# A decoder layer with eight experts: every row through its two chosen experts alone, in scattered tiles of 256 rows, with the maximum and exponential passes of two batches side by side

**Trace summary.** The page is one execution under the profiler, slowest core; times in us unless marked ns, Lnnn a source line. Parts: engine busy times, 40 slices in busy tenths (PEclk is TensorE's granted clock), DMA queues, the critical chain, the costliest instruction groups (busy, mean ns, idle before and its releaser), DMA issues.

```text
span 1043.4 us, 20687 instructions
## 1 busy us (share of the span) xinstructions
PE 846.9 (81%) x7864; PEld 657.2 (63%) x7864; DVE 685.8 (66%) x1598; ACT 644.2 (62%) x1121; POOL 452.7 (43%) x461
## 2 busy tenths in 40 slices
PE   3575788897878889887888988788897978888876
PEld 2252566766667676766667676666666666665765
DVE  2555676849576684958668494866858486675643
ACT  2253767566676747667675766667675666756753
POOL 3020453625363362626345262634536254551744
PEclk9696999899999999999999999999999989999999
DMA  5210100001010100101010010101001010100110
GB/s 106 65 42 10 41 11 22 27 10 47 12 41 16 42 7 10 47 11 41 16 41 8 10 47 10 47 11 41 15 2 46 11 47 10 42 11 2 48 46 6
DMA packets 23203, 29.39 MB, mean 28 GB/s; under 512 B 2233, under 2 KB 20033, under 8 KB 21057
## 3 DMA queue, kind: packets, MB, share of 16 engines
q1 hardware_dynamic: 23104, 28.07, 8.7%
HBM read 25.04 MB, written 2.23 MB: 26 GB/s over the span
## 4 chain that ended last, share of the span: by engine, by line
PE 43%; DVE 39%; ACT 7%; issue 7%; DMA 1%; POOL 1%; SPq 1%; DVEq 0%; POOLq 0%; ACTq 0%
PE U L1171 11%; DVE nmx L670 9%; PE R L981 6%; PE Y L995 5%; PE U L1158 3%; DVE acc L846 2%; PE Y L1158 2%; DVE xqs L311 2%; DVE kxs L317 2%; ACT L551 2%; DVE kxs L319 2%; DVE xqs L763 2%; PE R L925 2%; PE U L908 2%; DVE xqs L309 2%
## 5 line engine op out<-in xcount | busy, mean ns | idle before, releaser
L458 POOL TENSOR_TENSOR h_lo<-h_full,h_hi 128x512 fp32r<-128x512 f32 x256 | 330.3, 1308 | 168.2 <-ACT h_hi L591 166.8
L517 ACT ACTIVATE probs<-R 128x1024 f32<-128x1024 f32 x128 | 131.0, 1026 | 78.2 <-PE R L981 78.1
L670 DVE TENSOR_REDUCE nmx<-R 128x4 f32<-128x1024 f32 x128 | 152.3, 1214 | 12.1 <-PE R L954 12.1
L590 ACT ACTIVATE h_full<-Y 128x512 f32<-128x512 f32 x144 | 86.4, 600 | 103.3 <-PE Y L1158 102.9
L1171 PE MATMUL U<-h_hi,w_parts 128*128 128x256 f32 x896 | 139.6, 300 | 3.2 <-DVE prod L843 2.4
L1171 PEld LDWEIGHTS U<-h_hi,w_parts 128*128 128x128 f32 x896 | 119.0, 198 | 17.7 <-issue 16.2
L843 DVE TENSOR_TENSOR prod<-U,cw_bc 128x256 f32<-128x256 f32 x112 | 47.2, 422 | 95.9 <-PE U L1171 91.9
L1158 PE MATMUL Y<-x_hi,w_hi 128*128 128x256 f32 x288 | 91.9, 319 | 1.3 <-ACT h_hi L591 1.3
L981 PE MATMUL R<-qT_s,kT_s 64*128 64x256 bf16 x512 | 78.3, 278 | 11.0 <-DMA qT_s<-nmT 11.0
L590 ACT ACTIVATE h_full<-U 128x512 f32<-128x512 f32 x112 | 67.4, 602 | 31.8 <-PE U L1158 30.5
L591 ACT ACTIVATE h_hi<-Y 128x512 fp32r<-128x512 f32 x144 | 86.1, 598 | 0.0
(11 more groups left out here) (200 smaller groups left out, 1838.9 us busy)
## 6 DMA issues: line engine op xcount, KB each, us to landing
cw_bc<-cw_scratch SPq DMA_DIRECT2D x16, 1024.0 KB, 4.7
h_full<-in_L_ffn_w_dram SPq DMA_DIRECT2D x16, 256.0 KB, 3.0
x_sb<-in_x_dram SPq DMA_DIRECT2D x16, 128.0 KB, 2.1
out_dram<-x_out SPq DMA_DIRECT2D x16, 128.0 KB, 1.8
ctx_sb<-in_ctx_dram SPq DMA_DIRECT2D x32, 32.0 KB, 2.1
qT_s<-nmT SPq DMA_DIRECT2D x32, 12.0 KB
xqT_s<-x_nmT SPq DMA_DIRECT2D x32, 12.0 KB
cw_scratch<-cwT_sb SPq DMA_DIRECT2D x16, 8.0 KB
```

Source lines behind the costliest of these rows:

```text
L458: pool.tensor_tensor(h_lo[:, u % NSLOT, :], h_full[:, u % NFULL, :], h_hi[:, u % NSLOT, :].bitcast(FP32), ALU.subtract).then_inc(h_lo_read ...
L517: nc.scalar.activation(probs[:, q % 2, 1024 * (n % 2):1024 * (n % 2) + 1024], R[:, p:p + 2, :].rearrange("p a n -> p (a n)"), ACT.Exp, sca ...
L590: nc.scalar.activation(h_full[:, u % NFULL, :], hidden[:, :], ACT.Silu).then_inc(h_ready, 1)
L670: nc.vector.tensor_reduce(nmx[:, c, :, 2 * hg:2 * hg + 2], R[:, p:p + 2, :].rearrange("p a (g s) -> p a g s", g=2), AX.X, ALU.max, negate= ...
```

**Starting point.**

| what | value |
|---|---|
| time, median of 3 runs | 1048.27 us (1047.28 to 1051.7) |
| the profiled execution's own time, and its span | 1045.31 us, 1043.4 us |
| busy PE (matmuls), PE weight loads | 846.9 us (7864 matmuls), 657.2 us |
| busy DVE (VectorE) | 685.8 us |
| busy ACT (ScalarE) | 644.2 us |
| busy POOL (GpSimd) | 452.7 us |
| chain that ended last | PE 43%, DVE 39%, ACT 7%, issue 7% |
| moved by DMA | 29.39 MB |

**Task.**

```python
# x: (16, 256, 128), ctx: (16, 64, 128); 16 heads of 8; 8 experts of width 512, two of them per row
x = _layernorm(x + _L0_attn_ref(x, ...))             # softmax over 256 keys, binarized projections
x = _layernorm(x + _L0_xattn_ref(x, ctx, ctx, ...))  # softmax over 64 keys
x = _layernorm(x + _L0_ffn_ref(x, ...))

def _L0_ffn_ref(hidden_states, router_w, w1, w2, expert_scale):
    logits = xf @ router_w.T
    probs = jax.nn.softmax(logits, axis=-1)
    top_w, top_idx = jax.lax.top_k(probs, TOPK)          # TOPK = 2, E = 8
    top_w = jax.nn.softmax(top_w, axis=-1)
    combine = jnp.sum(jax.nn.one_hot(top_idx, E, dtype=xf.dtype) * top_w[..., None], axis=1)
    h = jax.nn.silu(jnp.einsum('td,efd->tef', xf, w1))
    y = jnp.einsum('tef,edf->ted', h, w2)
    y = y * expert_scale[None, :, None]
    out = jnp.einsum('te,ted->td', combine, y)
```

**Modification.** The router's two experts of each row now decide where the row goes. A row of the second layer norm's output, with its number, is written twice to DRAM by indirect DMAs (`place`, four per batch), into the region of each of its experts; `rank` finds the places with matmuls against a triangle of ones. Rows are then taken back in tiles of 256 rows of one expert (`fetch_rows`, with 1 MB of that expert's parted weights by `fetch`, from a table in DRAM); there are 39 tiles in all. A tile takes 12 matmuls up and 16 down (`up`, `down`) and four Silu passes, and its rows are scattered back to DRAM (`send`). 23 tiles run inside the pipeline, at most two in a step, where rows surely fill them; the other 16 run behind it (`TAIL`), with their subtraction on VectorE. Only then are the two results of each row fetched (`gather`), weighted, added and normed, batch after batch (`mix` and what follows). In the pipeline, the maximum pass of one batch (banks 0 and 1 of `R`) and the exponential pass of the batch before it (banks 2 and 3) take turns, so each has one tile of scores instead of two. The expert weights are parted as before, but stored to the table; blank rows are written over the regions step by step.

```diff
+TILE = 256
...
+NT = 2 * B * T // TILE + E - 1
+RSLOT = 4
...
+STEPS = B + 3
...
+NY = 4
...
+def tiles_known(b):
+
+    return NT if b == B - 1 else max(0, -(-(2 * T * (b + 1) - E * (TILE - 1)) // TILE))
...
+def tiles_of(b):
+    return range(tiles_known(b - 1) if b else 0, tiles_known(b))
...
+def tiles_in(i):
+
+    b = i - 4
+    return list(tiles_of(b)) if 0 <= b < B - 1 else []
...
+TAIL = list(tiles_of(B - 1))
...
+        def schedule(step, i):
...
+            pre, new, mid, old = steps_for(i), steps_for(i - 1), steps_for(i - 2), steps_for(i - 3)
+            tiles = tiles_in(i)
...
+            def tile(k, name, *a):
+                if k < len(tiles):
+                    step(name)(tiles[k], *a)
...
+            mid("exp", 0), new("maximum", 0)
...
+            mid("exp", 1), new("maximum", 1), old("exp_x", 0), old("exp_x", 1)
...
+            mid("exp", 2), new("maximum", 2), old("values_x", 0), old("values_x", 1), mid("values", 0)
+            old("collect_x"), mid("exp", 3), new("maximum", 3), pre("project_x"), mid("transpose_ctx")
+            old("normalize_x"), mid("exp", 4), new("maximum", 4), mid("context"), pre("project_qk"), mid("values", 1)
+            if 0 <= i - 1 <= B:
+                step("blank_rows")(i - 1)
+            old("norm_cross"), mid("exp", 5), new("maximum", 5), pre("project_v"), pre("split_k"), mid("split_context")
+            old("scale_cross"), mid("exp", 6), new("maximum", 6), mid("values", 2), pre("split_q"), old("transpose_x2")
+            mid("stack_context"), mid("exp", 7), new("maximum", 7), old("route"), pre("bias_x"), tile(0, "turn")
+
+            if i == 0:
+                prepare(2, 3, 4, 5)
+            if i == 1:
+                prepare(8, 9, 10, 11)
+            mid("values", 3), mid("collect"), new("split_max"), old("route_top"), tile(1, "turn"), mid("normalize")
+            old("route_weights"), tile(0, "up", 0), tile(0, "silu", 0), mid("transpose_y")
+            tile(0, "up", 1), tile(0, "silu", 1), old("rank"), mid("project_out"), mid("norm_self")
+            tile(1, "up", 0), tile(1, "silu", 0), old("place"), mid("scale_self"), pre("stack_k")
+            tile(1, "up", 1), tile(1, "silu", 1), mid("transpose_x1"), tile(0, "down"), tile(0, "finish")
+            mid("project_q"), mid("split_xq"), tile(0, "send"), tile(1, "down"), tile(1, "finish"), mid("stack_xq")
+            pre("stack_q"), mid("maximum_x", 0), mid("maximum_x", 1), tile(1, "send"), old("pick"), mid("split_max_x")
+            if 0 <= i - 1 < B:
+                step("load_ctx")(i - 1)
+            for j in tiles_in(i + 1):
+                step("fetch")(j), step("fetch_rows")(j)
+
+        def rest(step):
+
+            for j in TAIL[0:3]:
+                step("fetch")(j), step("fetch_rows")(j)
+            step("turn")(TAIL[0])
+            step("weigh")()
+            for j in TAIL:
+                step("up")(j, 0), step("silu")(j, 0), step("up")(j, 1)
+                if j + 1 < NT:
+                    step("turn")(j + 1)
+                if j > TAIL[0]:
+                    step("down")(j - 1), step("finish")(j - 1), step("send")(j - 1)
+                step("silu")(j, 1)
+                if j + 3 < NT:
+                    step("fetch")(j + 3), step("fetch_rows")(j + 3)
+            step("down")(NT - 1), step("finish")(NT - 1), step("send")(NT - 1)
+            for b in range(NY - 1):
+                step("gather")(b)
+            for b in range(B + 3):
+                if b + NY - 1 < B:
+                    step("gather")(b + NY - 1)
+                if b < B:
+                    step("mix")(b)
+                if 0 <= b - 1 < B:
+                    step("norm_ffn")(b - 1)
+                if 0 <= b - 2 < B:
+                    step("shift_ffn")(b - 2)
+                if 0 <= b - 3 < B:
+                    step("scale_ffn")(b - 3)
 
...
+            def fetch(j):
+
...
+                if j >= RSLOT:
+                    sp.wait_ge(down_ps, j - RSLOT + 1)
+                sp.dma_start(wb[:, s, :].bitcast(FP32), w_table[(n * 241) >> 12]).then_inc(weight_loaded[s], 16)
+
...
+            def gather(b):
+
...
+                if b >= NY:
+                    sp.wait_ge(ffn_resid, b - NY + 1)
+                for k in range(2):
+                    sp.dma_start(y_got[:, b % NY, k, :, :], y_of[b][:, k, :, :]).then_inc(y_fetched[b % NY], 16)
...
+            def place(b):
...
+                pool.wait_ge(rank_ps, b + 1)
+                pool.tensor_tensor(members[:, :, :], members[:, :, :], member[:, :, :],
+                                   ALU.add).then_inc(members_ready, 1)
...
+                pool.tensor_copy(x2_twin[:, :, 0:D], x2_all[:, b, :, 0:D]).then_inc(twin, 1)
+                pool.iota(x2_twin[:, :, D:D + 1].bitcast(I32).rearrange("p c o -> p (c o)"), [[P, C]], base=B * T + T * b,
+                          channel_multiplier=1).then_inc(twin, 1)
...
+                pool.wait_ge(twin, 2 * b + 3)
+                for c in range(C):
+                    for k, rows in enumerate((x2_all[:, b, c, :], x2_twin[:, c, :])):
+                        pool.indirect_dma_start(
+                            out=rows_dram[:, :],
+                            out_offset=bass.IndirectOffsetOnAxis(ap=slots_all[:, b, c, k:k + 1], axis=0),
+                            in_=rows, in_offset=None).then_inc(rows_sent, 16)
...
+            def send(j):
+
+                pool.wait_ge(tile_out, j + 1)
+                for c in range(C):
+                    pool.indirect_dma_start(
+                        out=y_dram[:, :],
+                        out_offset=bass.IndirectOffsetOnAxis(ap=xg[:, j % XSLOT, c, D:D + 1].bitcast(U32), axis=0),
+                        in_=y_rows[:, j % 2, c, :], in_offset=None).then_inc(y_sent[j % 2], 16)
...
+            def silu(j, h):
...
+                hidden = tile_banks(j)[1 + h]
+                nc.scalar.activation(h_full[:, u % 4, :], hidden, ACT.Silu).then_inc(h_ready, 1)
+                nc.scalar.activation(h_hi[:, u % 4, :], hidden, ACT.Silu).then_inc(silu_done, 1)
+
+            def finish(j):
+                if j >= 1:
+                    act.wait_ge(tile_out, j)
+                copy_out(y_low[:, :, :], tile_banks(j)[3].rearrange("p (c a d) -> p c a d", c=C, a=2)[:, :, 1, :],
+                         down_ps, j + 1, y_low_ready)
+
...
+            def turn(j):
+
+                dve.wait_ge(xh_ready, j + 1)
+                nc.vector.tensor_tensor(xl[:, j % 2, :], tile_banks(j)[0][:, 0:TILE], xh[:, j % 2, :].bitcast(FP32),
+                                        ALU.subtract).then_inc(xl_ready, 1)
+
...
+            def silu(j, h):
+                if j < TAIL[0]:
+                    return
+                u = 2 * j + h
+                dve.wait_ge(h_ready, u + 1)
+                dve.wait_ge(silu_done, u + 1)
+                nc.vector.tensor_tensor(h_lo[:, u % 4, :], h_full[:, u % 4, :], h_hi[:, u % 4, :].bitcast(FP32),
+                                        ALU.subtract).then_inc(h_lo_tail, 1)
...
+            def mix(b):
+
+                if b == 0:
+                    dve.wait_ge(w_ready, 1)
+                dve.wait_ge(y_fetched[b % NY], 32 * (b // NY + 1))
+                if b >= NY:
+                    dve.wait_ge(norm["ffn"]["out"], C * (b - NY + 1))
+                for c in range(C):
+                    nc.vector.scalar_tensor_tensor(r_ffn[:, b % NY, c, :], y_got[:, b % NY, 1, c, :], w_all[:, b, c, 1:2],
...
             def maximum(b, n):
-                c, hg, p = n // 4, n % 4, 2 * (n % 2)
+                c, hg = n // 4, n % 4
                 if n == 0:
                     pe.wait_ge(kT_ready, 2 * b + 2)
                     pe.wait_ge(qT_ready, 2 * b + 2)
-                if n >= 2:
-                    pe.wait_ge(score_max, 8 * b + n - 1)
+                if n >= 1:
+                    pe.wait_ge(score_max, 8 * b + n)
                 for g in (2 * hg, 2 * hg + 1):
                     for h2 in range(2):
                         rows = slice(ROWS * h2, ROWS * h2 + ROWS)
-                        mm = nc.tensor.matmul(R[:, p + h2, T * (g % 2):T * (g % 2) + T],
-                                              qT_s[rows, g, P * c:P * c + P], kT_s[rows, g, :], start=True, stop=True)
+                        mm = nc.tensor.matmul(R[:, h2, T * (g % 2):T * (g % 2) + T],
+                                              qT_s[rows, b % 2, g, P * c:P * c + P], kT_s[rows, b % 2, g, :], start=True, stop=True)
                 mm.then_inc(score_ps, 1)
 
...
             def exp(b, n):
 
-                q, p = n // 2, 2 * (n % 2)
+                q = n // 2
                 if n == 0:
                     pe.wait_ge(nmT_ready, b + 1)
+                    if b + 1 < B:
+                        pe.wait_ge(qT_ready, 2 * (b + 2))
+                    if tiles_by(b + 1):
+                        pe.wait_ge(silu_done, 2 * tiles_by(b + 1))
                 if n % 2 == 0 and n <= 2:
```

(159 more changed lines are left out.)

590 lines of the change are left out of this document (337 added, 253 removed).

**After the run.** The kernel now needs 3.7% more time.

The kernel got slower: 1088.33 us (1085.07 to 1091.65) against 1049.99 us for the kernel before on the same chip, a ratio of 1.037 with a 95% interval of 1.032 to 1.041. The profiled execution took 1085.07 us, its span is 1083.1 us (before: 1043.4).

A forecast was written before the change was run, and what follows sets the result against it. The prediction took dependence, no longer PE, as the bound: 85 us start, 15 steps of 48 us (720), last two steps 60, 16 tiles 96, gathering and mixing 48, in sum 1009 us; predicted 1010, range 925 to 1100.

The forecast's parts named there:

- All engines then have under 36 us of work in a step: In a pipeline step after the change, no engine has 36 us of work, so dependence sets the pace.
- A step is 48 us: Steady pipeline: score rounds of about 20 us plus a chain of 28 us; 15 such steps make 720 us.
- eight score rounds with the cross attention about 20 us: In each step, matmul then maximum beside exponential without a second buffer, about 2.2 us a round, cross attention between them.
- a chain of 28 us: In each step, from the values to the shifted cross maxima: some 21 us by instructions, 28 with tiles and routing between.
- The last two steps at 60 us: End of the pipeline, ahead of the 16 remaining tiles: the two last steps together take 60 us.
- 16 tiles behind at 6 us each, 96 us: Behind the pipeline: each tile loads 1 MB of weights, 4.7 us in a like transfer, with rows about 6 us.
- 16 batches of mixing at 3 us, 48 us: At the end of the kernel: gathering, mixing and norming 16 batches at 3 us adds 48 us.
- The start: Stretch ahead of the 15 pipeline steps: it was to stay at about 85 us.
- The way to be slower: Handshakes on in-order engines keep the pipeline step at 55 us, giving about 1110 us; slower had a chance of 0.32.

**Why the prediction was wrong.**

**The main cause.** The changed kernel is slower than before (1088.33 against 1049.99 us) because of a place in one in-order queue. GpSimd issues the four scatters of `place`, about 1 us each with 0.3 us between, ahead of the subtraction for the second tile's hidden rows. In eleven steps TensorE stands idle about 4.8 us for that subtraction, 53.1 us in all, and the cross attention's matmuls behind it on TensorE's queue, which end the step, wait with it. With `place` (the scatters, and on VectorE the three instructions that find their places) issued after the subtraction, and nothing else changed, the kernel took 1034.36 us, 1.4% faster than before (ratio 0.980 to 0.991). With the subtraction on VectorE and `place` left where it was it took 1052.63 us. Two ways of removing one wait, worth 54 and 36 us, settle it.

A third way lay in the kernel and was not tried. The kernel before waited for `h_lo` only ahead of the matmuls that read it; the new way down waits ahead of all its 16, though eight of them read `h_hi` alone. In the order of its loop four of those could run in the gap; they took 1.08 us behind a gap of 4.88.

The Trainium skill states the rule at work, in "PSUM — Partial Sum Buffer", section "Engine vs sequencer instructions": "ScalarE/VectorE/GpSimdE queues are strict FIFO." The trace agrees: the input of the subtraction was ready at 558.1 us and it began at 563.85, right behind the last scatter.

**Point by point.**

- *"All engines then have under 36 us of work in a step, and dependence becomes the bound"*: right in what it concludes. TensorE was busy 39 us of a step of 57.9 (67% in the steady part, at a granted clock of 0.80) and VectorE, the next, 31, so no engine limits a step.
- *A step is 48 us: eight score rounds with the cross attention about 20 us, and a chain of 28 us "with tiles and routing pushed between"*: this is the step that failed. With two tiles a step took 57.9 us. The forecast put tiles and routing into the chain with 7 us (28 instead of 21) and didn't look at which queue makes the tile's last operand, what stands ahead of it there, and what of the main chain stands behind the consumer. The rounds were sized too short as well: from the first to the eighth exponential alone they took 22.3 to 24.4 us. That a step without tiles took 48.0 us is luck, since the 48 was meant for one with tiles. 805.3 − 15 × 48 is 85 us of miss, the largest of all; moving the scatters took 43 us of it out of the 15 steps. Of the other 42, 22 us stay even with no tile in any step (741.8 us), and their cause is open.
- *The last two steps at 60 us*: wrong too, 95.0. With all tiles behind the pipeline they took 62.8, so here as well the missing part is tiles. Moving the scatters gave back 8 us of it (86.8), and another 7.4 us are TensorE's wait for the rows of the first tile behind the pipeline, which can be fetched only when `pick` has named its expert (with the scatters moved that wait was 9.5 us); the rest wasn't isolated.
- *16 tiles behind at 6 us each, 96 us*: about right in size, 86.6, but not as a sum of loads one after another. The loads (6.1 us to landing for the weights, 6.2 for the rows) are issued ahead and overlap, so that a tile came each 4.4 to 6.2 us. They still count: from 965 to 1047 us the rows' transfers are 36% of the chain that ended last. *16 batches of mixing at 3 us, 48 us*: 35.4.
- *The start "stays at about 85 us"*: 60.8 to the first exponential. The forecast was too long, though the stretch still became 14.8 us longer than before: up to this mark the kernel before took 46.0 us, so "stays" did not fit it either. From 30 to 60 us the trace has 275 GB/s of DMA at a share of 0.78, the stores of the weight table and of blank rows among it; that they make the start longer was read, not tried.
- *The way to be slower, "handshakes on in-order engines keep the step at 55 us", 1110 us*: this came close to what happened. It was named, with a step 3 us short of the real one, but without the queue or the hand-over that would do it.

The misses add up: +85 in the steps, +35 in the last two, −24 at the start, −9 and −13 behind, 74 us together, from the forecast sum of 1009 us to the span of 1083.

**Where the gain went even without the wait.** The removed work was real, but most of it was paid back elsewhere. With the scatters moved the 15 steps took 762.6 us instead of 892.1, a gain of 129.5; what follows them (the last two steps, 16 tiles, gather and mixing) took 212.8 us instead of 105.3, a loss of 107.5; the start lost 13.5. What is left is 8 us of span. Tiles are cheap where they hide: 23 of them moved out behind the pipeline cost 125 us there and saved 96 in it, and the kernel took 1114.79 us.

**What the clock did, and didn't.** The mean granted clock fell from 0.947 to 0.775 although TensorE had less to do; with the scatters moved it was 0.754, and that kernel was 54 us faster. In the wait it was 1.00, and in the 3.5 us of matmuls behind it 0.52, so about the lower of its two levels, 1.2 GHz. Keeping TensorE busy in the gap with 40 spare matmuls gave full clock behind it (0.64 us instead of 1.08 for the same four matmuls), but the time was 1084.54 us, ratio 1.036: the score rounds after it then ran slower, at 0.71 instead of 0.78. The slow clock moved, and full clock right behind the wait made the step no shorter. How much the lower clock costs over the whole kernel stays open.

**What to carry to other kernels.**

When work leaves a busy engine, the question is no longer how much each engine has left but what stands ahead of each hand-over in its in-order queue: for every operand that the bounding chain consumes, list what its producer's queue issues just before it. Scatters issued from GpSimd hold its queue for about 1.3 us each, so they belong behind the last thing that another engine is waiting for, and moving them is a change of one line. And a price per tile should be asked separately inside the pipeline and behind it: here it was 6.7 us for two inside, wait included, and 5.4 for one behind.

**What the runs showed of the hardware.**

- An indirect scatter of 128 rows held GpSimd 0.95 to 1.33 us, with 0.30 us to the next, and landed 2.3 to 2.4 us after its issue.
- VectorE's small parts got much faster in the kernel in which GpSimd makes 46 subtractions instead of 256. The same 128x256 subtraction of `xqs` took 426 to 1486 ns before, 1323 on average, and 453 after; at most 501, even while a scatter was being issued. The opposite shows where VectorE's norm now stands beside a subtraction on GpSimd: `x<-r_self` went from 360 to 665 ns on average (332 to 1280), and back to 436 with the subtractions on VectorE. The Trainium skill states in "SBUF — State Buffer", section "SBUF: two separate sides", that VectorE's instructions in a two-port mode or with two inputs in SBUF take a port pair that they share with GpSimd as an exclusive lock, held for a whole instruction, and that "the other fully blocks". The traces agree as far as the subtractions go: one of the two `x<-r_self` in each of ten steps stood beside a subtraction of about 1.27 us and took 1.28 us. Beside a scatter's issue `xqs` took 0.50 us at most, so that was hardly slowed.
- The granted clock was 1.00 while TensorE waited (2.34 us busy of 7) and 0.52 in the 3.5 us of work right behind the wait.
